# All of w2 asked for in one row after the first gathered rows, weight splits spread over three tiles, later gathers and MLP weights moved, another order in the tail

## The edit

- SyncE, no longer ScalarE's queue, asks for the five chunks of w2, once the third gather of the first unit has landed. It asks for them ahead of the stores and reloads of units 1 to 4.
- Which groups are plain is now set per chunk of w2 (`SPLIT_FROM`): tile 0 wholly, six groups of tile 1, two groups of tile 2. The splits of w2 are spread from before tile 0 to tile 2, and the first of them stands ahead of the first unit's `relu`.
- x1 of the units that have plain tiles is kept in SBUF (`x1_held`), for units 0 to 2.
- The ten gathers of units 3 and 4 are issued after the additions of tiles 0 and 1, in fives; before, they were issued one after each addition.
- The MLP's weights are asked for after unit 4, not after unit 3.
- TensorE's warm-ups at the start go from 7, 1, 1, 0 to 12, 1, 1, 1, w1 is folded ahead of the masks, and in the tail only the dense part of the MLP stands ahead of the last tile's sum. The part with `p1_t` fills the wait after it, in place of the bias matmuls and two warm-ups.

```diff
@@ -89,16 +89,22 @@
-    PLAIN = [tile == 0 for tile in range(TILES)]
-    HI_AT = [(0, 1), (0, 2), (0, 3), (0, 5), (0, 7)]
-    LO_W2_AT = [(0, 1), (0, 3), (0, 5), (1, 0), (1, 1)]
+    SPLIT_FROM = [1, 1, 2, 2, 3]
+    HI_AT = [None, (0, 3), (0, 7), (1, 3), (1, 8)]
+    LO_W2_AT = [None, (0, 6), (1, 8), (2, 2), (2, 6)]
+    HELD = [UNIT_START[u] < max(SPLIT_FROM) for u in range(UNITS)]
+    HELD_TILES = sum(n for n, held in zip(UNIT_TILES, HELD) if held)
+    LATE_GATHERS = [(2, 1, 1, 1)] * 2
...
     WARM_COLS = 256
-    WARM_UPS = (7, 1, 1, 0)
-    WARM_TAIL = (2, 2)
+    WARM_UPS = (12, 1, 1, 1)
+    WARM_TAIL = 2
@@ -143,7 +149,7 @@
         b2c = sb("b2c", [S, 1])
-        x1_first = sb("x1_first", [S, P])
+        x1_held = sb("x1_held", [S, HELD_TILES * P])
         x1_hi = sb("x1_hi", [S, NS], F32R)
@@ -239,6 +245,9 @@
+        def x1_of(u):
+            return x1_held[:, unit_cols(u)] if HELD[u] else x1_ps[:, 0:UNIT_TILES[u] * P]
@@ -286,9 +295,15 @@
             sp.dma_start(b2c[:], b2.rearrange("(s a) -> s a", a=1)).then_inc(b2_in, 16)
+            def load_w2(c):
+                sp.dma_start(w2[:, w2_chunks[c]], w2_t[:, w2_chunks[c]]).then_inc(w2_in[c], 16)
+            sp.wait_ge(first_rows[FIRST_GATHERS - 1], 16)
+            for c in range(len(w2_chunks)):
+                load_w2(c)
             for u in range(1, UNITS):
                 spread_factors(u, store_rows(u))
-                if u == 3:
+                if u == UNITS - 1:
                     sp.dma_start(dense[:], dense_t).then_inc(mlp_in, 16)
@@ -333,12 +348,12 @@
                     gather(u, j)
-            later = [(u, j) for u in range(3, UNITS) for j in range(SHAPES[u][2])]
+            later = iter([(u, j) for u in range(3, UNITS) for j in range(SHAPES[u][2])])
             for tile in range(TILES):
...
                     add_products(tile, j)
-                    if later:
-                        gather(*later.pop(0))
+                    for _ in range(LATE_GATHERS[tile][j] if tile < len(LATE_GATHERS) else 0):
+                        gather(*next(later))
@@ -378,10 +393,11 @@
                 pe.wait_ge(pairs_done, u * KT + t + 1)
-                if t == 0 and u:
+                if t == 0 and u and HELD[u - 1]:
+                    pe.wait_ge(x1_done, u)
+                elif t == 0 and u:
                     pe.wait_ge(p1_done, u)
-                    if u > 1:
-                        pe.wait_ge(lo_done, u - 1)
+                    pe.wait_ge(lo_done, u - 1)
                 last = nc.tensor.matmul(x1_ps[:, 0:UNIT_TILES[u] * P], w1s[:, t, :], far[u][:, t, :],
@@ -405,7 +421,7 @@
                 wait_bank(tile, g, at)
-                nc.tensor.matmul(out, x1_first[:, tile * P:(tile + 1) * P], w2[:, cols], start=True, stop=True
+                nc.tensor.matmul(out, x1_held[:, tile * P:(tile + 1) * P], w2[:, cols], start=True, stop=True
                                  ).then_inc(yv_full if KINDS[tile][g] == "V" else ya_full, 1)
@@ -440,27 +456,25 @@
-            def mlp_early():
+            def mlp_dense():
                 pe.wait_ge(mlp_in, 16 * 6)
...
                 for c in range(C1):
-                    cols = slice(c * P, (c + 1) * P)
-                    nc.tensor.matmul(h1_ps[c], wt1_dense[:, cols], dense[:], start=(c % HALF == 0), stop=False,
+                    nc.tensor.matmul(h1_ps[c], wt1_dense[:, c * P:(c + 1) * P], dense[:], start=(c % HALF == 0),
+                                     stop=False, skip_group_check=True)
+            def mlp():
+                for c in range(C1):
+                    nc.tensor.matmul(h1_ps[c], wt1[:, 0, c * P:(c + 1) * P], p1_t[:], start=False, stop=False,
                                      skip_group_check=True)
-                    nc.tensor.matmul(h1_ps[c], wt1[:, 0, cols], p1_t[:], start=False, stop=False,
-                                     skip_group_check=True)
-            def mlp():
+                pe.wait_ge(p2_done, TILES)
+                for c in range(C1):
+                    nc.tensor.matmul(h1_ps[c], wt1[:, 1, c * P:(c + 1) * P], p2_t[:], start=False, stop=True,
+                                     skip_group_check=True).then_inc(h1_full, 1)
                 for c in range(C2):
...
-                warm_up(WARM_TAIL[0], idle_ps)
-                pe.wait_ge(p2_done, TILES)
-                for c in range(C1):
-                    nc.tensor.matmul(h1_ps[c], wt1[:, 1, c * P:(c + 1) * P], p2_t[:],
-                                     start=False, stop=True, skip_group_check=True).then_inc(h1_full, 1)
                 for k in range(C1):
@@ -470,7 +484,7 @@
                 last.then_inc(h2_full, 1)
-                warm_up(WARM_TAIL[1], idle_ps)
+                warm_up(WARM_TAIL, idle_ps)
                 pe.wait_ge(h2_set, 1)
@@ -487,19 +501,18 @@
                 u = UNIT_OF[tile]
-                if tile == UNIT_START[u]:
-                    if PLAIN[tile]:
+                for g, n in groups:
+                    c = GM * g * S // CHUNK
+                    if tile < SPLIT_FROM[c]:
+                        if tile == 0:
+                            pe.wait_ge(w2_in[c], 16)
                         pe.wait_ge(x1_done, u + 1)
-                        pe.wait_ge(pairs_done, KT)
-                    else:
-                        pe.wait_ge(hi_done, u)
-                for g, n in groups:
-                    if PLAIN[tile]:
-                        pe.wait_ge(w2_in[GM * g * S // CHUNK], 16)
                         layer2_plain(tile, g, n)
                     else:
-                        if tile == 1:
-                            pe.wait_ge(w2_lo_set, GM * g * S // CHUNK + 1)
+                        if tile == UNIT_START[u] and g == 0:
+                            pe.wait_ge(hi_done, u)
+                        if tile == SPLIT_FROM[c]:
+                            pe.wait_ge(w2_lo_set, c + 1)
                         layer2_upper(tile, g, n)
@@ -515,7 +528,7 @@
                         sum_tile(tile - 1)
-            mlp_early()
+            mlp_dense()
             sum_tile(LAST)
@@ -536,11 +549,10 @@
                 out = x1_ps[:, 0:UNIT_TILES[u] * P]
-                if u == 0:
-                    nc.scalar.activation(x1_first[:], out, ACT.Relu, bias=b1c[:]).then_inc(x1_done, 1)
-                    return
-                nc.scalar.activation(x1_hi[:, unit_cols(u)], out, ACT.Relu, bias=b1c[:]).then_inc(hi_done, 1)
-                nc.scalar.activation(out, out, ACT.Relu, bias=b1c[:]).then_inc(x1_done, 1)
+                if u:
+                    nc.scalar.activation(x1_hi[:, unit_cols(u)], out, ACT.Relu, bias=b1c[:]).then_inc(hi_done, 1)
+                nc.scalar.activation(x1_held[:, unit_cols(u)] if HELD[u] else out, out, ACT.Relu, bias=b1c[:]
+                                     ).then_inc(x1_done, 1)
@@ -568,11 +580,10 @@
             act.dma_start(w1[:], w1_both).then_inc(w1_in, 16)
-            for c in range(len(w2_chunks)):
-                act.dma_start(w2[:, w2_chunks[c]], w2_t[:, w2_chunks[c]]).then_inc(w2_in[c], 16)
             act.wait_ge(near_full, 1)
...
             copy_x0(0)
+            split_hi(0)
             act.wait_ge(b1_in, 16)
@@ -617,14 +628,13 @@
                 dve.wait_ge(x1_done, u + 1)
-                nc.vector.tensor_tensor(x1_lo[:, unit_cols(u)], x1_ps[:, 0:UNIT_TILES[u] * P], x1_hi[:, unit_cols(u)],
-                                        ALU.subtract).then_inc(lo_done, 1)
+                nc.vector.tensor_tensor(x1_lo[:, unit_cols(u)], x1_of(u), x1_hi[:, unit_cols(u)], ALU.subtract
+                                        ).then_inc(lo_done, 1)
...
                     dve.wait_ge(x1_done, 1)
-                x1 = x1_ps[:, 0:UNIT_TILES[u] * P] if u else x1_first[:]
-                nc.vector.tensor_reduce(p1_t[:, unit_batch(u)], x1.rearrange("s (b d) -> s b d", d=D), AX,
+                nc.vector.tensor_reduce(p1_t[:, unit_batch(u)], x1_of(u).rearrange("s (b d) -> s b d", d=D), AX,
                                         ALU.add).then_inc(p1_done, 1)
@@ -664,16 +674,17 @@
             nc.vector.tensor_copy(picks[:], pick.unsqueeze(2).broadcast_to(every)).then_inc(picks_set, 1)
+            dve.wait_ge(w1_in, 16)
+            nc.vector.tensor_tensor(w1s[:], w1[:, 0], w1[:, 1], ALU.add).then_inc(w1_fold, 1)
             for j in range(FIRST_GATHERS):
...
                                         own[0:n].unsqueeze(2).broadcast_to(every), ALU.mult).then_inc(masked_set, 1)
-            dve.wait_ge(w1_in, 16)
-            nc.vector.tensor_tensor(w1s[:], w1[:, 0], w1[:, 1], ALU.add).then_inc(w1_fold, 1)
             for t in range(KT):
                 multiply_pairs(0, t)
+            split_w2_lo(0)
             for tile in range(TILES):
```

## The program it belongs to

```python
# e: (512, 39, 16), the embedding rows of 39 tables, picked by ids
def cin_layer(x0, xk, W, b):
    out = jnp.einsum('bhd,bmd,shm->bsd', xk, x0, W) + b[None, :, None]
    return jax.nn.relu(out)
x1 = cin_layer(e, e, W1, b1)           # W1: (128, 39, 39)
x2 = cin_layer(e, x1, W2, b2)          # W2: (128, 128, 39)
z = jnp.concatenate([x1.sum(-1), x2.sum(-1)], axis=-1)
h = jnp.concatenate([z, dense_ctx], axis=1)
h = jnp.maximum(h @ W_top1 + b_top1, 0.0)   # 272 -> 512
h = jnp.maximum(h @ W_top2 + b_top2, 0.0)   # 512 -> 256
y = h @ W_top3                              # 256 -> 1
```

## The kernel as it stood

| | us |
|---|---|
| time, median of 3 runs (lowest to highest) | 123.39 (122.52 to 124.06) |
| the profiled execution, its own time | 121.61 |
| its span on the slowest core, core 0 (all cores: 113.5 to 119.8) | 119.8 |
| TensorE busy | 103.5 |
| VectorE, GpSimd, ScalarE busy | 65.5, 64.7, 59.2 |
| idle of TensorE before the products of layer 1 (line 385) | 6.9 |
| idle of TensorE before the first rows' layout (line 354) | 5.0 |
| granted TensorE clock of core 0, mean | 0.913 |

### One profiled run, no edit

How to read it: one execution, slowest core, us unless ns; L and a number is a source line. 1 busy time by engine, 2 the same in 40 slices (tenths; PEclk the granted TensorE clock), 3 DMA queues, 4 the chain that set the end, 5 groups by cost and what they waited for, 6 DMA issues and landing times.

```text
span 119.8 us, 1588 instructions; the slowest of 8 cores (113.5 to 119.8 us)
## 1 busy us (share of the span) xinstructions
PE 103.5 (86%) x450; PEld 79.2 (66%) x450; DVE 65.5 (55%) x209; ACT 59.2 (49%) x195; POOL 64.7 (54%) x60
## 2 busy tenths in 40 slices
PE   6940889899919849897949999999999999999994
PEld 5720679734216437684827888788888888887893
DVE  0100514008995965644429956759947787766010
ACT  0040000148986530537861749686649697884100
POOL 1777870001999561686397416769536779780000
PEclk9997555559999995999999999999999999999999
DMA  4599970611530100049972103610000000000000
GB/s 48 110 236 289 333 256 4 161 25 16 202 113 3 16 8 8 9 78 215 178 183 59 20 1 90 200 41 0 0 3 0 3 5 0 0 0 0 0 0 0
DMA packets 10813, 8.72 MB, mean 73 GB/s; under 512 B 4931, under 2 KB 9732, under 8 KB 10805
## 3 DMA queue, kind: packets, MB, share of 16 engines
q1 hardware_dynamic: 9278, 5.05, 18.8%
q10 hardware_dynamic: 855, 3.42, 9.6%
q0 software_dynamic: 672, 0.17, 1.5%
HBM read 8.40 MB, written 0.23 MB: 72 GB/s over the span
## 4 chain that ended last, share of the span: by engine, by line
PE 59%; DMA 15%; issue 9%; DVE 5%; ACT 4%; ACTq 4%; SPq 1%; POOL 1%; DVEq 0%; POOLq 0%
DMA far<-x_scratch 10%; PE x_ps L385 10%; PE yv L416 6%; PE ya L416 5%; PE ya L421 5%; PE ya L417 5%; PE yv L417 5%; PE yv L421 5%; PE x_bank L426 4%; ACTq L572 3%; DVE w_lo L660 2%; PE ya L408 2%; PE ya L364 2%; DMA rows<-table,ids_sb 2%; PE yv L408 2%
## 5 line engine op out<-in xcount | busy, mean ns | idle before, releaser
L553 ACT ACTIVATE prod<-ya,x 128x128 f32<-128x128 f32 x160 | 45.7, 374 | 26.3 <-PE ya L421 20.9
L648 DVE SCALAR_TENSOR_TENSOR vacc<-yv,x,vacc 128x128 f32<-128x128 f32 x136 | 38.8, 344 | 14.8 <-PE yv L421 12.8
L328 POOL TENSOR_TENSOR pacc<-pacc,prod 128x512 f32<-128x512 f32 x22 | 28.3, 1287 | 12.7 <-ACT prod L553 11.6
L308 POOL DMA_INDIRECT rows<-table,ids_sb x21 | 22.7, 1082 | 4.8 <-issue 3.2
L385 PE MATMUL x_ps<-far,w1s 120*128 120x256 f32 (+1 forms) x70 | 18.9, 386 | 6.9 <-DVE far L616 6.9
L325 POOL TENSOR_TENSOR pacc<-prod 128x512 f32<-128x512 f32 x8 | 10.3, 1290 | 22.4 <-ACT prod L553 22.4
L385 PEld LDWEIGHTS x_ps<-far,w1s 120*128 120x128 f32 x70 | 13.0, 225 | 11.7 <-DVE far L616 9.7
L416 PE MATMUL ya<-w_hi,x_hi 128*128 128x512 f32 x35 | 16.4, 468 | 0.6 <-ACT x_hi L542 0.6
L416 PE MATMUL yv<-w_hi,x_hi 128*128 128x512 f32 (+1 forms) x35 | 15.9, 454 | 0.0
L421 PE MATMUL ya<-w_hi,x_lo 128*128 128x512 f32 x35 | 14.1, 402 | 0.0
L417 PE MATMUL ya<-w_lo,x_hi 128*128 128x512 f32 x35 | 14.1, 402 | 0.0
(11 more groups left out here) (71 smaller groups left out, 103.2 us busy)
## 6 DMA issues: line engine op xcount, KB each, us to landing
far<-x_scratch SPq DMA_DIRECT2D x9, 280.0 KB
w<-w_t ACTq DMA_DIRECT2D x4, 512.0 KB
wt<-w_top SPq DMA_DIRECT2D x2, 512.0 KB
w<-w_both ACTq DMA_DIRECT2D x1, 840.0 KB, 7.8
w<-w_t ACTq DMA_DIRECT2D x1, 448.0 KB
far<-x_scratch SPq DMA_DIRECT2D x3, 140.0 KB
near<-x_scratch SPq DMA_DIRECT2D x3, 120.0 KB
rows<-table,ids_sb POOLq DMA_INDIRECT x21, 3.1
```

The lines of the kernel that those rows point to most:

```text
L308: nc.gpsimd.indirect_dma_start(out=rows[u][0:n, j * D:(j + 1) * D], out_offset=None, in_=table, in_offset=bass.IndirectOffsetOnAxis(ap=ids ...
L328: nc.gpsimd.tensor_tensor(out, out, pr[:, j + 1, :], ALU.add).then_inc(added, 1)
L553: last = nc.scalar.activation(prod[:, tile % PROD_BUFS, k, j * S:(j + 1) * S], bank[:, j * S:(j + 1) * S], ACT.Copy, scale=x0_scalar(tile, ...
L648: nc.vector.scalar_tensor_tensor(out=half, in0=bank[:, j * S:(j + 1) * S], scalar=x0_scalar(tile, GM * g + j), in1=half, op0=ALU.mult, op1 ...
```

## Measured

The kernel now needs 3.8% less time.

The kernel takes 118.19 us (117.90 to 118.37, four runs) against 123.05 us before on the same chip: a ratio of 0.9617 with a 95% interval of 0.9565 to 0.9669, 4.9 us less. The 123.39 us given ahead is the median of three of the four runs of before; the fourth took 122.70. Executions in which the cores of one die were held back are left out of the times compared; where that leaves a single one it is said, and the profiles of before and of experiments 2, 3, 5 and 7 are of such executions, so that their stretches show which wait was there rather than its exact size.

What follows compares the result with a forecast made beforehand. The prediction took TensorE to bound the kernel. Start 2, tiles 4.5, less 1.3 for plain groups, plus tail 0.6 gave 5.8 us; a better clock might add 1. It predicted 117 us, range 113 to 121.

Steps and rivals of the forecast that it cites:

- eight plain groups: Eight more plain groups would cost TensorE some 0.15 us each, giving 1.3 us back.
- the largest term: Tile 0 and the next 23.60 us: about 4.5 of 7.1 us of TensorE idle removed.
- three things named in a single term: Fewer splits in tile 0, earlier gathers, and unit 3's data not slowed by the MLP weights: together about 4.5 us.
- The start, 2 us: At the start, w2 out of the way brings the first rows about 3.5 us sooner; 2 us counted.
- what 12 warm-ups hold back: At the start, 12 warm-ups at the old pace end near 11.6 us and hold the layout back.
- Tiles 0 and 1, 4.5 less 1.3 us: Tile 0 and the next 23.60 us: about 4.5 us of idle removed, less 1.3 us for eight more plain groups.
- the way to end slower: w2 ahead of unit 1's stores and reloads on one queue: TensorE idles some 5 us, about 126 us; slower 0.04.
- The tail, 0.6 us: At the last tile's sum, matmuls moved behind it replace 0.64 us of warm-ups in the wait: 0.6 us gained.
- half of that: Half of the early MLP, which stood ahead of the last tile's sum, moves behind the sum into a wait.

Runs made afterwards that it cites:

- experiments 2: The changed kernel with w2 asked for at the start on ScalarE's queue, as in the kernel before: 117.35 us, ratio 0.9402 to the kernel before.
- 3: The kernel before with only the warm-ups changed, to 12, 1, 1, 1: 123.83 against 124.07 us, medians of all executions, none of which could be kept.
- 5: The kernel before with the spread splits alone, with x1 kept in SBUF: 126.71 us, ratio 1.0219 to the kernel before.
- 7: The changed kernel with the late gathers one after each addition and the MLP weights after unit 3, as before: 125.64 us, ratio 1.0088 to the kernel before.

## Looking back

### Why the prediction was right, and which of its steps failed

**The total held.** I forecast 117 us, 113 to 121, faster. It came to 118.19 us: 4.9 us less where the sum had 5.8 (its 1.3 us for eight plain groups at 0.15 us each should be 1.2). That the total came out is partly luck: the largest term failed, another was earned and then lost again, and the part without which nothing would have been gained was one of three things named in a single term.

**The main cause** is that the last ten gathers are issued in fives in tiles 0 and 1 and the MLP's weights are loaded after unit 4, so that unit 3's data is no longer late. With these two put back and all else changed, the kernel took 125.6 us, a ratio of 1.009 to the old kernel: nothing of the 4.9 us was left. With them alone in the old kernel, the one execution that can be compared took 121.4 us against 123.7 and 124.1, and the cores' mean span was 115.0 us for 118.5 (116.3 over all its executions); the whole change has 114.3 on that chip. So they bring 2.2 to 3.5 of the 4.2 us of the mean span, and the tail, 1.3 us, most of the rest.

They act in three ways. First, unit 3's `far` took 11.63 us to land beside the weights before, VectorE waited 0.8 to 3.7 us for it on seven of eight cores, and TensorE stood idle for 1.77 us on core 0; after, nobody waits for it. Second, in tile 0 a split of w2 on VectorE took 2.26 us on every core of the old kernel, as an addition on GpSimd fell into it, and 1.22 us on every core with only the gathers and weights moved; TensorE's wait behind it fell from 2.87 to 1.83 us on cores at the full clock. Third, they keep the spread splits from doing harm, and that is why putting them back cost more than they bring alone. The changed kernel has VectorE split w2 in tile 2 behind the products of unit 3, so when `far` is late, TensorE waits 4.0 us on three cores for a split of w2 that needs nothing from unit 3. The Trainium skill, "PSUM — Partial Sum Buffer", section "Engine vs sequencer instructions", says that "ScalarE/VectorE/GpSimdE queues are strict FIFO"; the trace agrees: the split ran at 60.51 us, right behind the product that waited 3.13 us for its DMA. The spread splits alone, with unit 3 as late as before, made the old kernel slower, 126.7 against 124.4 us.

**The start, 2 us.** The step was "Without w2 in the way I expect the rows about 3.5 us sooner", less what 12 warm-ups hold back. VectorE took up the rows only 1.0 us sooner (10.82 for 11.85 us): the folding of w1, put ahead of them, ended at 10.90 us, when the rows had already landed. And the warm-ups held nothing: they took 8.29 us, not 10.4, as from 6.9 us on they ran at twice the pace. On the slowest core layer 2 began at 17.94 us instead of 23.45, as the first layer ran at 2.4 GHz instead of 1.2 GHz; in the mean of the cores 20.5 for 22.4, so about the 2 us. But it was not worth that, as TensorE then waits for unit 1's data instead: with 7 warm-ups again the kernel took 117.4 us, with w2 at the start again 117.35 us. In the latter layer 2 began 2.1 us later in the mean of the cores (22.6 for 20.5 us), and unit 3's transposes came 1.7 us sooner (52.1 for 53.8).

The Trainium skill, "TensorE: Matmul & The Clock Gate", section "Part 1: The HAM clock gate (the "warmup" mystery)", says that the throttled state is the default and activity releases it. The traces agree in part: before, after 5.0 us of idle, core 0 had 0.50 granted from 12 to 24 us, and after, core 0 had 1.0 throughout. But core 5 of the changed kernel, with the same 12 warm-ups and 2.8 us of idle behind them, for 2.0 on core 0, still fell to 0.54 for 12 to 18 us.

**Tiles 0 and 1, 4.5 less 1.3 us.** This step failed: "Fewer splits in tile 0, earlier gathers, and unit 3's data ... should remove about 4.5 of it". From the first matmul of layer 2 to unit 3's transposes the cores took 33.0 us before (31.9 to 33.7) and 33.3 after (30.4 to 38.0). Tile 0 gave 1.5 us, and tile 1 took back 1.8, as TensorE now waits up to 5.9 us for `near` of units 1 and 2. The mechanism stood in the prediction as the way to end slower, at "some 5 us" of idle, and it did happen; it was outweighed, not absent. The prediction blamed the common queue for it. With w2 on the other queue at the same time the kernel took 117.9 us and still waited 2.1 us on a core: unit 1's last store took 7.1 to 8.6 us to land in the changed kernel, and 10.3 to 11.0 here, though it was asked for sooner. With w2 at the start that store took 2.3 to 3.3 us, no wait for `near` was left on any core, and the cores' mean span fell from 114.0 to 111.8 us. So it is the moment of w2's transfer, not its queue. Fewer splits in tile 0 brought nothing: with the splits back in their old place and all else changed the kernel took 117.3 us. The price of the plain groups was sized right: where TensorE is busy throughout, the two of tile 2 cost 0.31 us (49.88 for 49.57).

**The tail, 0.6 us.** The mechanism was right and the size too small: 1.3 us on a core at full clock, from the dense matmuls to TensorE's last. The stretches of before (core 0; the columns are length, busy times, clock) are up to the sum of the last tile, up to the first matmul with `p2_t`, and to the end:

```profile
108.76:111.73 2.97, 2.97 (x19) 2.49 (x19) 1.07 (x5) 0.72 (x3) 0.00 (x0) 1.00 0.00 0
111.73:114.33 2.60, 2.60 (x23) 2.37 (x22) 0.28 (x1) 0.37 (x1) 0.00 (x0) 1.00 0.00 0
114.33:118.07 3.74, 3.74 (x34) 3.37 (x32) 0.58 (x2) 0.28 (x1) 0.00 (x0) 1.00 0.00 0
```

and of after (core 0), the same three:

```profile
101.12:102.15 1.03, 1.03 (x10) 0.96 (x9) 0.93 (x5) 0.72 (x3) 0.00 (x0) 1.00 0.00 0
102.15:104.68 2.53, 2.53 (x24) 2.45 (x23) 0.42 (x2) 0.37 (x1) 0.00 (x0) 1.00 0.00 0
104.68:109.10 4.42, 4.42 (x37) 3.98 (x36) 0.58 (x2) 0.28 (x1) 0.00 (x0) 1.00 0.00 0
```

The forecast took "half of that" as moved at unchanged cost. Alternating, the four matmuls of the dense part (17 rows) and the four with `p1_t` (128 rows) took 2.97 us. In two blocks they took 1.03 and 0.95 us (103.73 to 104.68 us). That is 1 us that the forecast did not have. The bias matmuls, 0.59 us, have only changed their place, from the second stretch to the third. The tail was not run alone, so this rests on the traces; every core of every kernel with the new tail took at least 7.99 us for it, and with the old one at least 9.32.

**What stays open**: how the 4.9 us divide, and which of the two, gathers or MLP weights, frees unit 3's data; they were only moved together. The tail has 1.3; the late gathers and weights alone 0.8 to 2.4; w2's moment takes back about 2 per core. The rest lies in changes that were only undone one by one, each without loss. No kernel had both the splits and the late gathers and weights put back, which would show what these two bring in the changed kernel without the harm of the spread splits. The spread splits may be worth something once w2 comes early (tile 0 took 11.95 us so); that pair was not isolated.

### What to carry to other kernels

An operation placed in the queue of an in-order engine waits for everything ahead of it. Before spreading work over later stages, look at what the neighbour ahead waits for; here a split of w2 stood behind a DMA wait, and the same spreading lost 2.2% alone and lost nothing once that data came early. Look also at what GpSimd does at the same moment: moving its gathers made a VectorE operation 1 us shorter that nobody had touched. And undo parts one at a time even when the forecast held: of the five parts here, the two that had the largest share in the forecast, w2's place and the splits, brought nothing, and without the one named in half a sentence nothing was gained.

### What the runs showed of the hardware that I had not expected

- Matmuls of 17 and of 128 rows in turn cost 0.37 us each (2.97 for eight); in blocks of one kind 0.26 and 0.24 (1.03 and 0.95 for four).
- The clock differs by core in one execution of one program: after, core 0 had 1.00 in the mean and core 5 0.938, with low stretches that begin at different times. The four kernels that differ from the changed one only in warm-ups or in w2's request, it among them, took 117.35 to 118.2 us all the same.
- The same transfer takes very different times by what moves beside it: unit 1's last store took 7.1 to 8.6 us beside w2, 10.3 to 11.0 with w2 on another queue, and 2.3 to 3.3 with w2 out of the way.
- VectorE and GpSimd held each other up: a split of 128x1024 on VectorE took 2.26 us with an addition of GpSimd inside it and 1.22 beside a gather. Where the split had begun first, in tile 2 of the changed kernel, it kept its 1.22 us, and the addition took 1.70 instead of 1.27.
- The clock also fell with no idle before it: in the repeated run of the changed kernel core 3 had TensorE busy without a gap from 54.3 to 105.3 us, and a granted clock of 0.87 from 65 to 75 us; it took 51.0 us for what takes 49.9 on cores that stayed at 1.00.
